# One more tile of exponentials a head in the running sums instead of a tile sum on TensorE

**Profile.** The page is one execution under the profiler, slowest core; times in us unless marked ns, Lnnn a source line. Parts: engine busy times, 40 slices in busy tenths (PEclk is TensorE's granted clock), DMA queues, the critical chain, the costliest instruction groups (busy, mean ns, idle before and its releaser), DMA issues. The chain is left out here.

```text
span 717.5 us, 15434 instructions; the slowest of 8 cores (714.6 to 717.5 us)
## 1 busy us (share of the span) xinstructions
PE 656.5 (91%) x4703; PEld 396.7 (55%) x4712; DVE 519.8 (72%) x747; ACT 372.6 (52%) x692; POOL 512.8 (71%) x264
## 2 busy tenths in 40 slices
PE   0589999899799999999999999999999999899874
PEld 0157776678555555555555555555555555455641
DVE  3898779757767778678687776786786877545675
ACT  2653334211146666566666666665665667754333
POOL 1975778746688779779788797797797977910245
PEclk9999999999869999999999999999999999999875
DMA  8900324463560220202203302122033000000011
GB/s 237 307 18 0 119 91 160 174 193 125 140 162 2 67 62 22 69 24 61 68 10 69 73 9 68 37 47 68 10 72 70 10 1 11 9 1 9 0 45 74
DMA packets 23694, 50.09 MB, mean 70 GB/s; under 512 B 4064, under 2 KB 6880, under 8 KB 22176
## 3 DMA queue, kind: packets, MB, share of 16 engines
q1 hardware_dynamic: 23616, 49.11, 24.3%
HBM read 31.79 MB, written 14.68 MB: 65 GB/s over the span
## 5 line engine op out<-in xcount | busy, mean ns | idle before, releaser
L856 ACT ACTIVATE p_exponentials<-banks 128x512 f32<-128x512 f32 x512 | 278.2, 595 | 159.2 <-PE banks L905 158.7
L183 DVE TENSOR_REDUCE maxima<-banks 128x1 f32<-128x1024 f32 x240 | 283.1, 1211 | 105.6 <-PE banks L172 105.3
L882 POOL TENSOR_TENSOR p_exp_sums<-p_exp_sums,p_exponentials 128x1024 f32<-128x1024 f32 x120 | 282.0, 2403 | 0.4 <-ACT p_exponentials L856 0.4
L913 PE MATMUL banks<-p_exponentials,v 128*32 128x256 f32 x2048 | 143.5, 386 | 0.0
L882 POOL TENSOR_TENSOR p_exp_sums<-p_exponentials 128x1024 f32<-128x1024 f32 x30 | 70.9, 2382 | 72.4 <-ACT p_exponentials L856 72.4
L905 PE MATMUL banks<-p_q_rows,p_k_rows 98*128 98x512 f32 x256 | 96.9, 439 | 3.1 <-ACT p_exponentials L856 3.0
L905 PE MATMUL banks<-rows_of_head 98*128 98x512 f32 x256 | 98.2, 446 | 0.4 <-ACT p_exponentials L856 0.4
L913 PEld LDWEIGHTS banks<-p_exponentials,v 128*32 128x32 f32 x2048 | 53.7, 109 | 54.7 <-issue 32.7
L172 PE MATMUL banks<-p_k_rows,p_q_rows 96*128 96x512 f32 x256 | 71.0, 398 | 0.1
L905 PEld LDWEIGHTS banks<-p_q_rows,p_k_rows 98*128 98x128 f32 x256 | 43.0, 187 | 50.0 <-issue 46.0
L905 PEld LDWEIGHTS banks<-rows_of_head 98*128 98x128 f32 x256 | 44.2, 191 | 46.9 <-issue 42.0
(11 more groups left out here) (129 smaller groups left out, 802.0 us busy)
## 6 DMA issues: line engine op xcount, KB each, us to landing
p_k_rows<-scratch_k SPq DMA_DIRECT2D x24, 256.0 KB, 4.7
rows_of_head<-scratch_k SPq DMA_DIRECT2D x21, 256.0 KB, 4.6
scratch_k<-p_rotated_hi SPq DMA_DIRECT2D x8, 512.0 KB, 3.4
scratch_k<-p_rotated_then_lo SPq DMA_DIRECT2D x8, 512.0 KB, 3.4
p_cos_sin_cos<-in_rope SPq DMA_DIRECT2D x4, 768.0 KB, 9.5
rows_of_head<-scratch_q SPq DMA_DIRECT2D x24, 128.0 KB, 4.8
p_q_rows<-scratch_q SPq DMA_DIRECT2D x24, 128.0 KB, 4.8
x<-in_x SPq DMA_DIRECT2D x8, 256.0 KB, 12.1
```

The costliest lines, as they stand in the source:

```text
L183: dve.tensor_reduce(mx[:, h % 2, r // 2, r % 2:r % 2 + 1], scores, AX.XY, ALU.max).then_inc(used, 1)
L856: act.activation(ex[:, kt % RING, c * 512:(c + 1) * 512], p_b[:, c, :], ACT.Exp, scale=SCALE).then_inc(exp_done, 1)
L882: pool.tensor_tensor(dst, first, ex[:, k % RING, :], ALU.add).then_inc(added, 1)
L913: mm = pe.matmul(p_o[c * HD:(c + 1) * HD, 0:QC], v_all[:, kt, h * HD:(h + 1) * HD], ex[:, kt % RING, c * QC:(c + 1) * QC], start=(kt == 0) ...
```

**Starting point.**

| what | value |
|---|---|
| time, median of 3 runs | 721.07 us (719.11 to 766.44) |
| the profiled execution's own time | 719.37 us |
| its span, slowest core | 717.5 us (the cores 714.6 to 717.5) |
| TensorE (PE) busy | 656.5 us, 91% |
| VectorE (DVE) busy | 519.8 us, 72% |
| GpSimd (POOL) busy | 512.8 us, 71% |
| ScalarE (ACT) busy | 372.6 us, 52% |

**Computes.**

```
x = x + 0.5 * ffn(layernorm(x))          # rows quantised to int8, times a 512x512 int8 weight
x = x + attention(layernorm(x))          # 16 heads of 32, rotary embedding
x = x + 0.5 * ffn(layernorm(x))

# of attention, for one head:
scores = (q @ k.T) / sqrt(32)            # 2048 x 2048
out    = softmax(scores) @ v             # softmax = exp(s - max) / sum over the keys of exp(s - max)
```

**Patch.** Tile 12 joins the even running sum, and TensorE no longer sums it. `POOL_ADDS`, which is built from the two lists, has eleven adds a head instead of ten. The waits follow from the lists: a ring buffer of tile 12 is now free after its product with v and its add, and the wait for the PSUM bank of the sums (`sum_bank_free`) stands ahead of tile 13 instead of 12. In head 15 VectorE does the eleventh add, since it does all of that head's adds.

```diff
-    EVEN = [0, 2, 4, 6, 8, 10]
+    EVEN = [0, 2, 4, 6, 8, 10, 12]
     ODD = [1, 3, 5, 7, 9, 11]
-    PE_TILES = [12, 13, 14, 15]
+    PE_TILES = [13, 14, 15]
 
     POOL_ADDS = sorted([(k, 0) for k in EVEN[1:]] + [(k, 1) for k in ODD[1:]])
```

**Forecast.** TensorE's never-empty queue was taken to bound the attention stage: from about 720 us, minus 6.9 us for sixteen tile sums, with the GpSimd adds free, gives 713.2 us, range 710.5 to 717.5 us.

**After the run.** Faster: a run takes 0.83% less time than it did.

After the change the kernel takes 714.17 us (median of 6 runs, 712.94 to 763.73) against 720.8 us before (median of 6, 718.81 to 766.44). The ratio is 0.9917, with a 95% interval from 0.9899 to 0.9935: faster by 0.8%, about 6.0 us of 720. The two highest values are disturbed executions, which the ratio leaves out.

The account below looks back on a forecast made before the run.

Parts of the forecast that it names:

- What bounds the stage: Middle of attention stage: TensorE, busy 30.00 of 30.00 us, sets the pace; work leaving its queue comes off in full.
- The size of the tile sum: TensorE, each head: eight matmul instructions leave, priced at 0.43 us by group starts, 6.9 us over sixteen heads.
- The add on GpSimd: GpSimd, each head: an eleventh add of 2.35 us fits; 25.9 us of adds in 28.2 leaves 2.3 us idle.
- VectorE's extra add in the last head: Last head: VectorE's extra add falls into a stretch where it has room; no cost was counted.
- The strongest way to slower: Idle time before each head's first add is no slack; 15 heads grow 1.9 us each, about 749 us; slower by over 2%: 3%.
- Neither ScalarE nor TensorE should meet a new wait: Attention heads: tile 12's add ends before its ring buffer is wanted, TensorE's sums come later; no added wait was counted.

**Why the prediction was right, and where a step of it missed.**

**What bounds the stage: right.** The reading was that TensorE's queue sets the pace of the attention stage, as it was busy in 30.00 of 30.00 us there. The main cause of the measured gain of about 6.0 us is this: eight matmul instructions less a head in a queue that is never empty. With the tile sum left out and no add in its place, heads came 27.98 to 28.01 us apart, as ordinary heads do after the change, against 28.43 before.

**The size of the tile sum: right within 0.02 us.** It was priced at 0.43 us, by the distance of the starts of neighbouring groups, not at the 0.61 us that a group shows as busy time. A head gained 0.45 us. Sixteen give 7.2 us, where 6.9 was forecast. The Trainium skill, in "TensorEngine Tiling (Array Packing)", section "When to Use Tiling", says that a stationary operand 32 columns wide allows four column tiles side by side. The kernel has such matmuls, four to a tile sum and each to its own 32 partitions of the bank, and the trace agrees: their eight instructions are shown with 0.379 us each and take 0.61 us together, so they overlap and their durations do not add up.

**The add on GpSimd: right that its time is free.** Eleven adds took 25.8 us of a head of 28.0, and 2.2 us of idle time stayed ahead of the next first add, where 2.3 was forecast. (The forecast took its length of a head, 28.6 us, from head 8, the one long head; the others had 28.43.) VectorE's extra add in the last head found room as forecast: from its copy to its last tile sum that head went from 29.8 to 29.4 us. With the add done and the tile sum kept as well, an ordinary head stayed at 28.43 us. The Trainium skill, in "GPSIMD Engine Reference", section "Key points", warns that GpSimd shares its SBUF interfaces with VectorE, with contention when a VectorE instruction has two SBUF inputs. VectorE's maxima have one input, in PSUM, and the trace shows no cost: their median was 1215 ns before the change and after it, though GpSimd was busy 11% longer beside them. Where the two did meet, the trace agrees with the warning: with a fourteenth tile added, GpSimd's adds of head 14 ran into VectorE's first add of head 15, which has two SBUF inputs, and that add took 5.76 us instead of 1.22. The change itself kept 2.5 us between them.

**The strongest way to slower: wrong, and shown to be so.** It was that the idle time ahead of each head's first add is needed, because the adds release ring buffers in a tight chain (749 us). With a fourteenth tile added as well, twelve adds a head left GpSimd no idle time at all; heads still came 27.56 us apart at first, and only after the adds had fallen behind for several heads did ScalarE wait for one (0.40 us, later 1.26), and heads went to GpSimd's 28.1 us. So the idle time was slack, and the ring a further cushion, by an estimate from six heads with 0.55 us too little each of more than 3 us.

**"Neither ScalarE nor TensorE should meet a new wait": this step missed, by 1.1 us.** At four places, tile 0 of heads 3, 7 and 11 and tile 14 of head 14, ScalarE's exponential began 0.28 us late, and TensorE, which may write the next scores only behind it, lost as much. Not the adds took this time but one more wait a head in ScalarE's instruction stream, for the ring buffer of tile 12. With that wait merged into the one for tile 11, and the eleven adds and the shorter TensorE queue as in the change, all four places were back at their ordinary length, and the kernel took 712.88 us where the one before had 719.99 in the same rounds. With the tile sum kept and the add done, the four were there, and the kernel was 0.17% slower than before. The traces show what the wait did: ScalarE's instructions start 0.28 us late at places 128 apart in its stream, in every run, and with 96 instructions a head in place of 95 these places fall on the same tiles every four heads, three times on one that TensorE waits for.

The account then closes: sixteen heads of 0.45 are 7.2 us, less four times 0.28 makes 6.1. From the first exponential to the last tile sum the profiles have 462.0 us before and 456.0 after (each stretch as the median of eight cores), which is 6.0, and the measured ratio is worth 6.0 as well. The predicted 713.2 us lies 1.0 below the measured 714.17. The forecast took 6.9 us of gain where 6.0 was measured, a difference in which two misses partly cancel, 0.3 us too little from the sums and 1.1 us of delay left out, and it started from 720 us where 720.8 was measured. That the total came out so near is in part luck. What the chip does at those places of the stream stays open.

**What to carry to other kernels.**

Where one engine's queue is never empty, price work taken from it by the distance between the starts of neighbouring groups, and check the engine that takes it over against the length of a whole period: eleven adds of 2.35 us fit into TensorE's 28.0 us, twelve (28.1 us) did not fit into its 27.56. Moving a tile to an engine with slack also adds a wait for whoever reuses its buffer; where two such waits follow one another on the same counter, one is enough. Here that was worth 0.28 us in four heads, but by the number of instructions in the stream and not by the wait itself: with 95, 96 and 97 instructions a head the late starts stood on different tiles. And where VectorE adds with two SBUF inputs, see that GpSimd's adds are done by then: one such add cost 4.5 us more when they were not. Distances between equal points of successive periods show differences of 0.3 us that the times of whole runs hardly resolve.

**What the runs showed of the hardware that was not expected.**

ScalarE's instructions start late at places 128 apart in its stream. There an exponential began 0.34 us after its wait instead of 0.06, in every run and on every core, and the cost depends on who waits for it: nothing to the distances in the kernel before, with 95 instructions a head, and 0.28 us at four places with 96. It was so with and without TensorE's tile sum (heads of 28.26 against 27.98, and of 28.69 against 28.43), and it went away when one wait a head was taken out.

VectorE has late starts at multiples of 128 places too: a maximum in head 8 began 0.42 to 0.43 us after its wait instead of 0.065, and TensorE's wait for it ended 0.35 us later in that head than in head 7 (one core of the kernel before). By the traces this is why head 8 was longer than its neighbours by 0.21 to 0.26 us in every run; no run moved it, as none changed VectorE's stream ahead of it.

A VectorE add with both inputs in SBUF took 5.76 us instead of 1.22 when it met GpSimd's adds, standing through two of them and ending 1.1 us after the last. VectorE's maxima, with their one input in PSUM, took 1.2 us whether GpSimd was busy for 25 or for 28 of 30 us.
